# A sort's last piece spread over 15 filter batches, its groups' table by one compare, and two vector products of a graph layer joined

### Which function is being tuned?

```python
def _forward(x, idx_i, idx_j, f_ij, rcut_ij, r_ij, W_in2f_s, W_in2f_v, Wf1, bf1, Wf2, bf2, W1_s, W1_v, W2_s, W2_v):
    ...
    h = shifted_softplus(f_ij @ Wf1 + bf1)
    W = (h @ Wf2 + bf2) * rcut_ij[:, None]
    ...
    agg = jax.ops.segment_sum(x_ij, idx_i, num_segments=n)
    S = agg[:, :2 * F] @ (W1_s / np.sqrt(2 * F))
    V = jnp.einsum('nmi,mc->nci', agg[:, 2 * F:8 * F].reshape(n, 2 * F, 3), W1_v) / np.sqrt(2 * F)
    S = shifted_softplus(S)
    S = S @ (W2_s / np.sqrt(C))
    V = jnp.einsum('nci,cd->ndi', V, W2_v) / np.sqrt(C)
    return jnp.concatenate([S, V.reshape(n, 3 * C)], axis=1)
...
edge_index = jnp.stack([src, dst])
x = x + _L0_gnn_ref(_layernorm(x, axis=-1), src, dst, edge_attr_20, edge_weight, edge_attr_3, ...)
x = x + _L0_ffn_ref(_layernorm(x, axis=-1)[None], L0_ffn_w_up, L0_ffn_w_down)[0]
```

### What does the change do?

The third piece of the sort gets 12 filter steps per ten buckets in place of 8 (60 steps over the piece, 15 batches). The 48 passes of the table go: the partitions each compare their own bucket's first group with all group numbers in one instruction, and a TensorE product with ones adds the partitions up; VectorE copies the result after the third piece. In the node layers the two weights of the vector channels are multiplied with each other once (w12), and each tile's vector channels go through the one product, with the aggregated tile as the stationary operand; the vectors of a batch's first two tiles come ahead of the wait for the softplus. ScalarE then copies only the 128 scalar values of a tile instead of 512.

```diff
@@ sort_and_filter
             pe.wait_ge(starts_ok, 1)
+            nc.tensor.matmul(ps_x[:].rearrange("p k n -> p (k n)")[:, 0:NG], ones_h[:], begun[:], start=True, stop=True)\
+              .then_inc(summed, 1)
...
+            link(nc.vector.tensor_tensor(own_first[:], first[:], ident[:, 0:64], ALU.mult))
+            link(nc.vector.tensor_reduce(own[:, 0:1], own_first[:], AX.X, ALU.add))
+            link(nc.vector.tensor_tensor(own[:, 1:2], const[:, C_TRI + NB:C_TRI + NB + 1], const[:, C_TRI + 1:C_TRI + 2],
+                                         ALU.subtract))
+            nc.vector.tensor_scalar(begun[:], const[:, C_GRP:C_GRP + NG], own[:, 0:1], own[:, 1:2], ALU.is_ge, ALU.mult)
             nc.vector.tensor_copy(blank_i[:], blank_f[:]).then_inc(starts_ok, 1)
...
-                per = (0, 4, 8)[w]
+                per = (0, 4, 12)[w]
...
             link(nc.vector.memset(bkt_f[:], 0.0))
-            with dve.Fori(0, (NB - 1) // 8) as b8:
-                link.enter(b8, 10)
-                for k in range(8):
-                    link(nc.vector.scalar_tensor_tensor(out=bkt_f[:, 1:], in0=const[:, C_GRP:C_GRP + NG],
-                                                        scalar=first[:, ds(8 * b8 + k + 1, 1)], in1=bkt_f[:, 1:],
-                                                        op0=ALU.is_ge, op1=ALU.add))
-                    if k % 2 == 1:
-                        filter_step(steps + 4 * b8 + k // 2, k // 2, steps // 4 + b8)
-                link.leave((NB - 1) // 8)
-            steps += 4 * ((NB - 1) // 8)
+            dve.wait_ge(summed, 2)
+            link(nc.vector.tensor_copy(bkt_f[:, 1:], ps_x[:].rearrange("p k n -> p (k n)")[:, 0:NG]))
@@ node_layers
-        sT = agg[:, :, 0:D].rearrange("p j (k n) -> p j k n", k=4)
+        sT = agg[:, :, 0:P]
...
             pe.wait_ge(scaled, 1)
+            for k in range(2):
+                mm = nc.tensor.transpose(ps_t[:, k * P:(k + 1) * P], w1v[:, k, :], ident)
+            mm.then_inc(joined, 1)
+            pe.wait_ge(scaled, 2)
+            for k in range(2):
+                mm = nc.tensor.matmul(ps_o[:, 0, k * P:(k + 1) * P], w1v_t[:, k, :], w2v[:], start=True, stop=True)
+            mm.then_inc(joined, 1)
+            pe.wait_ge(scaled, 3)
...
                 for k in range(2):
-                    nc.tensor.matmul(ps_1[:, b, 0:P], w1s[:, k, :], agg[:, j, k * D:k * D + P],
-                                     start=(k == 0), stop=(k == 1), skip_group_check=True)
-                for k in range(2):
-                    mm = nc.tensor.matmul(ps_1[:, b, P:], w1v[:, k, :], agg[:, j, k * D + P:(k + 1) * D],
+                    mm = nc.tensor.matmul(ps_1[:, b, 0:P], w1s[:, k, :], agg[:, j, k * D:k * D + P],
                                           start=(k == 0), stop=(k == 1), skip_group_check=True)
                 mm.then_inc(first_ok, 1)
-            def back(i, j):
-
-                t = i * TB
-                pe.wait_ge(x1_ok, ONE + t + (j - 1 if j else 0))
-                for k in range(4):
-                    mm = nc.tensor.matmul(ps_2[:, j % 2, k * P:(k + 1) * P], sT[:, j, k, :],
-                                          (w2s if k == 0 else w2v)[:], start=True, stop=True)
-                mm.then_inc(second_ok, 1)
+            def back_vectors(i, j):
+
+                pe.wait_ge(x1_ok, ONE + i * TB + (j - 1 if j else 0))
+                for c in range(1, 4):
+                    for k in range(2):
+                        nc.tensor.matmul(ps_2[:, j % 2, c * P:(c + 1) * P], agg[:, j, k * D + c * P:k * D + (c + 1) * P],
+                                         w12[:, k, :], start=(k == 0), stop=(k == 1), skip_group_check=True)
+
+            def back_scalars(i, j):
+                nc.tensor.matmul(ps_2[:, j % 2, 0:P], sT[:, j, :], w2s[:], start=True, stop=True,
+                                 skip_group_check=True).then_inc(second_ok, 1)
...
             def batch(i, first, last):
+                pe.wait_ge(x2_ok, ONE + i * TB)
+                for j in range(2):
+                    back_vectors(i, j)
                 pe.wait_ge(sT_ok, ONE + i + 1)
-                pe.wait_ge(x2_ok, ONE + i * TB)
                 for j in range(TB):
-                    back(i, j)
+                    if j >= 2:
+                        back_vectors(i, j)
+                    back_scalars(i, j)
                     if not first:
                         project(i - 1, j)
...
-                nc.scalar.copy(sT[:, j], ps_1[:, j % 2, :].rearrange("p (k n) -> p k n", k=4)).then_inc(vT_ok, 1)
+                nc.scalar.copy(sT[:, j], ps_1[:, j % 2, 0:P]).then_inc(sT_taken, 1)
```

More of the change, by code:

```diff
@@ L144, in sort_and_filter @@
         bkt_f = m.sb("bkt_f", [P, NG + 1])
+        begun = m.sb("begun", [P, NG], BF16)
+        own_first = m.sb("own_first", [P, 64])
+        own = m.sb("own", [P, 2])
         ident = const[:, C_ID:C_ID + P]
@@ L1016, in node_layers @@
         w1v = m.sb("w1v", [P, 2, P])
+        w1v_t = m.sb("w1v_t", [P, 2, P])
+        w12 = m.sb("w12", [P, 2, P])
         w2s = m.sb("w2s", [P, P])
@@ L1058, in node_layers @@
         soft_ok = m.sem("soft_ok")
-        vT_ok = m.primed("vT_ok")
+        joined = m.sem("joined")
+        sT_taken = m.primed("sT_taken")
         sT_ok = m.primed("sT_ok")
@@ L1162, in first_layer @@
                 pe.wait_ge(agg_in[j], 16 * i + 16)
-                pe.wait_ge(vT_ok, ONE + i * TB + (j - 1 if j else 0))
+                pe.wait_ge(sT_taken, ONE + i * TB + (j - 1 if j else 0))
                 for k in range(2):
-                    nc.tensor.matmul(ps_1[:, b, 0:P], w1s[:, k, :], agg[:, j, k * D:k * D + P],
-                                     start=(k == 0), stop=(k == 1), skip_group_check=True)
-                for k in range(2):
-                    mm = nc.tensor.matmul(ps_1[:, b, P:], w1v[:, k, :], agg[:, j, k * D + P:(k + 1) * D],
+                    mm = nc.tensor.matmul(ps_1[:, b, 0:P], w1s[:, k, :], agg[:, j, k * D:k * D + P],
                                           start=(k == 0), stop=(k == 1), skip_group_check=True)
                 mm.then_inc(first_ok, 1)
-            def back(i, j):
-                t = i * TB
-                pe.wait_ge(x1_ok, ONE + t + (j - 1 if j else 0))
-                for k in range(4):
-                    mm = nc.tensor.matmul(ps_2[:, j % 2, k * P:(k + 1) * P], sT[:, j, k, :],
-                                          (w2s if k == 0 else w2v)[:], start=True, stop=True)
-                mm.then_inc(second_ok, 1)
+            def back_vectors(i, j):
[7 more added lines that the diff above has]
+                                 skip_group_check=True).then_inc(second_ok, 1)
             def turn_codes(i, j, parts, ready):
@@ L1213, in batch @@
                         project(i - 1, n)
-                pe.wait_ge(vT_ok, ONE + (i + 1) * TB)
+                pe.wait_ge(sT_taken, ONE + (i + 1) * TB)
                 for j in range(TB):
@@ L1242, in _ @@
             nc.scalar.mul(w1s[:], w1s[:], float(1 / np.sqrt(2 * P)))
+            nc.scalar.mul(w2s[:], w2s[:], float(1 / np.sqrt(P)))
             nc.scalar.mul(w1v[:], w1v[:], float(1 / np.sqrt(2 * P)))
-            nc.scalar.mul(w2s[:], w2s[:], float(1 / np.sqrt(P)))
             nc.scalar.mul(w2v[:], w2v[:], float(1 / np.sqrt(P))).then_inc(scaled, 1)
+            act.wait_ge(joined, 1)
+            nc.scalar.copy(w1v_t[:], ps_t[:, 0:2 * P].rearrange("p (k n) -> p k n", k=2)).then_inc(scaled, 1)
+            act.wait_ge(joined, 2)
+            nc.scalar.copy(w12[:], ps_o[:, 0, 0:2 * P].rearrange("p (k n) -> p k n", k=2)).then_inc(scaled, 1)
             act.wait_ge(ternary, 1)
@@ L1265, in take_first @@
                 act.wait_ge(first_ok, ONE + i * TB + j + 1)
-                nc.scalar.copy(sT[:, j], ps_1[:, j % 2, :].rearrange("p (k n) -> p k n", k=4)).then_inc(vT_ok, 1)
+                nc.scalar.copy(sT[:, j], ps_1[:, j % 2, 0:P]).then_inc(sT_taken, 1)
             def softplus(i):
                 act.wait_ge(sT_ok, ONE + i)
-                act.wait_ge(vT_ok, ONE + (i + 1) * TB)
-                link(nc.scalar.activation(soft[:], sT[:, :, 0, :], ACT.Abs))
+                act.wait_ge(sT_taken, ONE + (i + 1) * TB)
+                link(nc.scalar.activation(soft[:], sT, ACT.Abs))
                 link(nc.scalar.activation(soft[:], soft[:], ACT.Exp, scale=-1.0))
@@ L1366, in batch @@
                 dve.wait_ge(soft_ok, i + 1)
-                nc.vector.scalar_tensor_tensor(out=sT[:, :, 0, :], in0=sT[:, :, 0, :], scalar=0.0, in1=soft[:],
+                nc.vector.scalar_tensor_tensor(out=sT, in0=sT, scalar=0.0, in1=soft[:],
                                                op0=ALU.max, op1=ALU.add).then_inc(sT_ok, 1)
```

### Where does the old version spend its time?

How to read it: one execution, slowest core, us unless ns; L and a number is a source line. 1 busy time by engine, 2 the same in 40 slices (tenths; PEclk the granted TensorE clock), 3 DMA queues, 4 the chain that set the end, 5 groups by cost and what they waited for, 6 DMA issues and landing times. The chain is left out here.

```text
span 5725.2 us, 104182 instructions
## 1 busy us (share of the span) xinstructions
PE 4856.1 (85%) x25138; PEld 3309.6 (58%) x25139; DVE 3876.7 (68%) x7233; ACT 2661.9 (46%) x6623; POOL 3346.1 (58%) x3663
## 2 busy tenths in 40 slices
PE   0789999989999999999999758876777777664998
PEld 0334455547888888888888634442222222264776
DVE  8987566647888888888888667754555555465554
ACT  0677877766666666666666423330000000021333
POOL 1577777766777777767777400007777777533333
PEclk7899999999999999999999878889999999955999
DMA  6555677767777777777777732207777777783776
GB/s 259 219 206 216 243 271 274 277 232 247 250 254 256 249 253 255 251 253 255 251 256 250 238 118 75 75 30 207 208 209 209 209 209 209 164 296 118 134 135 115
DMA packets 412007, 1207.12 MB, mean 211 GB/s; under 512 B 83292, under 2 KB 96816, under 8 KB 411184
## 3 DMA queue, kind: packets, MB, share of 16 engines
q0 software_dynamic: 227488, 725.83, 41.8%
q10 hardware_dynamic: 63360, 234.32, 13.0%
q1 hardware_dynamic: 121104, 246.36, 12.0%
HBM read 819.38 MB, written 386.87 MB: 211 GB/s over the span
## 5 line engine op out<-in xcount | busy, mean ns | idle before, releaser
L1469 POOL DMA_INDIRECT p_got<-table_b,p_index x880 | 837.3, 951 | 912.5 <-ACT p_index L1459 635.1
L831 POOL DMA_INDIRECT p_got<-table_a,p_words x880 | 936.7, 1064 | 562.0 <-DMA p_words<-rows 277.6
L1497 PE MATMUL p_ps_a<-p_got,p_hot 128*128 128x512 f32 x1760 | 832.7, 618 | 310.8 <-DMA p_got<-table_b,p_index 204.8
L368 POOL DMA_INDIRECT rows<-p_stage,p_index x784 | 809.9, 1033 | 414.1 <-issue 347.2
L859 PEld LDWEIGHTS p_ps_a<-p_hot,p_m 128*128 128x128 f32 x5280 | 728.5, 191 | 233.2 <-issue 0.6
L894 ACT ACTIVATE p_hot<-p_hot,p_words 128x128 f32<-128x128 f32 x2640 | 820.0, 389 | 14.8
L392 PE MATMUL p_ps_w<-p_wf,p_h 128*128 128x512 f32 x1568 | 822.5, 606 | 0.0
L944 DVE SCALAR_TENSOR_TENSOR p_sums<-p_sums,edge_keep,p_ps_a 128x1024 f32 x441 | 564.5, 1280 | 349.7 <-PE p_ps_a L862 349.7
L1497 PEld LDWEIGHTS p_ps_a<-p_got,p_hot 128*128 128x128 f32 x1760 | 324.9, 194 | 818.3 <-issue 749.7
L862 PE MATMUL p_ps_a<-p_hot,p_m 128*128 128x128 f32 x5280 | 734.0, 275 | 0.0
L859 PE MATMUL p_ps_a<-p_hot,p_m 128*128 128x128 f32 x5280 | 731.8, 275 | 0.0
(11 more groups left out here) (328 smaller groups left out, 7434.3 us busy)
## 6 DMA issues: line engine op xcount, KB each, us to landing
p_words<-rows ACTq DMA_DIRECT2D x440, 520.0 KB, 4.0
rows<-p_zeros SPq DMA_DIRECT2D x98, 520.0 KB, 2.7
p5b_rows<-moe SPq DMA_DIRECT2D x112, 256.0 KB, 3.4
agg<-p_sums SPq DMA_DIRECT2D x49, 512.0 KB, 4.5
p_agg<-agg SPq DMA_DIRECT2D x49, 512.0 KB, 4.7
p_got<-table_a,p_words POOLq DMA_INDIRECT x880
p_got<-table_b,p_index POOLq DMA_INDIRECT x880, 3.7
p_feat<-in_edges SPq DMA_DIRECT2D x98, 128.0 KB, 2.5
```

The source lines that it names most:

```text
L368: nc.gpsimd.indirect_dma_start(out=io["rows"], out_offset=bass.IndirectOffsetOnAxis(ap=index[:, k, c:c + 1], axis=0), in_=stage[:, k, c, : ...
L831: nc.gpsimd.indirect_dma_start(out=got[:, u, c, :], out_offset=None, in_=io["table_a"], in_offset=bass.IndirectOffsetOnAxis(ap=words[:, u, ...
L1469: nc.gpsimd.indirect_dma_start(out=got[:, k, c, :], out_offset=None, in_=io["table_b"], in_offset=bass.IndirectOffsetOnAxis(ap=index[:, k, ...
L1497: nc.tensor.matmul(ps_a[:, g, :], hot[:, u % 2, c, :], got[:, u, c, :], start=(c % 2 == 0), stop=(c % 2 == 1)).then_inc(spent, 1)
```

### How fast was the old version?

| quantity | value |
|---|---|
| time, median of 3 runs | 5715.06 us (5710.93 to 5718.66) |
| the profiled execution, its own time | 5727.05 us |
| span of the profiled execution | 5725.2 us |
| busy share TensorE / VectorE / ScalarE / GpSimd | 85% / 68% / 46% / 58% |
| scatters of sorted rows, first to last start | 160.3 to 1273.0 us |
| first load of the sorted rows by the next stage | 1290.5 us |
| mean granted TensorE clock | 0.937 |

### Did it help?

Run time went down by 0.57%.

The kernel with the change takes 5682.84 us (median of 5 runs, 5680.80 to 5686.43) against 5715.06 us: a ratio of 0.9943, 95% interval 0.9933 to 0.9954, so 26 to 38 us less.

| mark in the trace (us) | before | after | moved |
|---|---|---|---|
| first scatter of sorted rows | 160.3 | 161.7 | +1.4 |
| last scatter of sorted rows | 1273.0 | 1257.0 | -16.0 |
| last store of the edge sums (end of the unchanged stage between) | 3251.6 | 3233.8 | -17.8 |
| first gather of the second graph layer (end of the node layers) | 3871.7 | 3833.2 | -38.5 |
| end of the span (unchanged stages) | 5725.2 | 5679.1 | -46.1 |

A forecast was written before the change was run, and what follows sets the result against it. The prediction took VectorE to pace the third sort piece and TensorE to bound the node layers' back part. Sort and node layers summed to 5715 - 27 - 15 = 5673 us, between 5645 and 5695 us.

The forecast's parts named there:

- The sort's term: Sort: 29 us saved on slow filter steps, less perhaps 2 us for delayed first filters; together about -27 us.
- the node layers' term: Node layers: a batch shrinks by about 2.5 us; six batches give about -15 us.
- the down part: Node layers, beside the down products: VectorE's wait bounds the gain at 0.78 us per tile, 5.5 us per batch.
- I expect TensorE's pace throughout: Third sort piece: with 12 steps per ten buckets TensorE sets the pace, 75 scatters in 100 us against 66.
- 20 further steps move into the piece and cost what they did: Third sort piece: 20 more filter steps move in at unchanged cost; a later step takes 5.33 us.
- The 40 steps that were slow before: Third sort piece: filter steps of 6.06 us against 5.33 us later; 40 x 0.73 = 29 us saved.
- The table brings little by itself: Sort: the table's 32.4 us of VectorE bring little, since they lay beside filter steps that TensorE paced.
- 2 us had been forecast: Start of the sort: the new compare delays the first filters by perhaps 2 us.
- the back part: Node layers: two tiles' vectors hide in the softplus wait, five pay; it grows by about 3 us per batch.
- The rival, all seven tiles paying for their vectors: Back part 7 us per batch, shorter first layer gives nothing, sort stays VectorE-paced: 5764 us; chance of slower 0.02.

### Why was the prediction right in sign and too large?

The forecast was 5673 us, 42 us less than before: 27 us from the sort and 15 us from the node layers. Measured were 5682.84 us, 32 us less. Run apart, the sort's part brought 12.6 us (5706.40 against 5718.99 us, the kernel before as timed beside these runs) and the node layers' part 18 us (5700.88 against 5718.99 us). The sort's term was over twice what it brought, the node layers' term 3 us too small. The time still fell inside the stated range because the range was wide; that the node layers made up 3 us of the sort's shortfall was luck.

**The main cause.** Two things were gained. In the node layers the vector products of a batch's first two tiles run while TensorE would wait for the softplus, and the down part of a batch is freed of the wide first-layer products: a batch went from 75.1 us to 71.6 us. With only the early start of those two tiles taken back, a batch took 75.1 us and the time was 5718.41 us against 5717.91 us. In the sort VectorE no longer holds up the third piece: GpSimd's wait for rows there fell from 0.14 us to 0.02 us per scatter, and the last scatter started 11 to 16 us earlier. With the table by one compare but the steps of the third piece left as they were the kernel took 5718.30 us, with the steps spread as well 5706.40 us.

**The step that failed: "I expect TensorE's pace throughout".** The forecast took 66 scatters in 100 us for the third piece before and 75 for it after, the rate of a later stretch in which it held TensorE for the pacing engine. With VectorE's burden spread, the piece reached only 71 to 73. GpSimd, which issues the scatters, became the engine that never rests: 1.09 us per scatter and 0.32 us between two. The scatters are that long in good part because VectorE's scans run beside them. With the scans' zeros read from PSUM (the memory that TensorE writes to) in place of SBUF, and otherwise only the copy of the table's result moved, the scatters took 1.01 us in place of 1.10 us, the rate rose to 74 to 75, and the kernel took 5696.75 us, 9.7 us less than with the sort's part alone. The trace of the kernel before had the limit already: in the third piece its scatters took 1.10 us, and with 0.31 us between them that is 1.41 us whoever else is relieved; only the 0.14 us of waiting could go while the scans ran as they did. The later stretch itself was not clearly TensorE's: there too (515 to 640 us of the kernel before) none of 93 gaps between scatters was over 0.4 us; its scatters were shorter, 1.03 us.

**"20 further steps move into the piece and cost what they did."** They cost more: in the piece a step takes four scatters at 1.41 us, 5.6 us, against 5.33 us where they were, so 20 x 0.3 = 6 us of the gain were given back. The 40 steps that were slow before went from 6.16 us (four times 1.54 us, the pace in 285 to 500 us) to 5.64 us, 21 us less. 21 - 6 = 15 us, near the 16 us of the traces and the 12.6 us of the runs.

**The table brings little by itself: right.** With the table by one compare and nothing else the kernel took 5718.30 us against 5718.99 us. Whether TensorE paced the steps beside the table, as the forecast had it, or GpSimd did, stays open. The first scatter started 1.4 us later, where 2 us had been forecast; with the old sort another trace has it 0.9 us later too, so most of this may be variation.

**Node layers: mechanism right, sum too small.** The down part, from the first quantized hidden row to the next softplus's add, was to give at most 5.5 us per batch and gave 6.2 us (28.95 to 22.74 us); the back part, from the softplus's add to the first absolute maximum, was to cost 3 us and cost 2.7 us (18.88 to 21.58 us). That is 3.5 us in place of 2.5 us per batch. The 5.5 us were meant as a bound: VectorE's wait for the down products, 32.0 us, shared over 41 tiles. But the window's edge cut off one batch's first and longest wait, and seven of the tiles were the last batch's, which has no first layer beside it and waited 2.0 us; a batch with one waited 6.9 us, and after the change 1.2 us. So the bound was read too low. In the traces the first batch gives 5.5 us, five more give 3.5 us each, and the last, which has no first layer after it, costs 2.3 us: 20.7 us, against 18 us in the runs. The rival, all seven tiles paying for their vectors, is what the kernel does without the early start: the back part then grows by 5.5 us (24.38 us), where 7 us had been feared, and the down part still gives 5.5 us (28.95 to 23.46 us).

The Trainium skill (SBUF — State Buffer, "Who interferes with whom") says that a VectorE instruction with two SBUF inputs contends with a GpSimd instruction that reads SBUF, and one with at most one SBUF input outside the two-port modes does not. By that rule the scan with its zeros in PSUM leaves the scatter alone, if the scatter, whose row numbers lie in SBUF, counts as such a GpSimd instruction. The run agrees: 1.01 us per scatter in place of 1.10 us on average, and 0.96 us in place of 1.48 us for the scatters that start beside a scan.

### What carries over to other kernels?

When an engine that sets the pace is relieved, the next pace is not that of a quieter stretch: read it from the engines' rows with the load that the new schedule will have beside them, the "issue" gaps of a DMA queue included. Before work is moved to a place with more instructions in sum, look for a wait that it can fill: here the same products gained 18 us in a wait and nothing behind it. Work that is taken off an engine that isn't pacing brings nothing by itself (32 us of VectorE's here), but may free the place that another change needs.

### What did the runs show of the hardware?

A scatter of 128 rows by GpSimd takes 0.96 us where VectorE leaves it alone, but up to 1.86 us while VectorE runs operations with two SBUF inputs. The timelines of GpSimd and of VectorE after the change, 405.6 to 411 us (start, length, what; x2 joins two instructions):

```profile
405.65 0.96 POOL L371 DMA_INDIRECT rows<-p_stage,p_index  x1 [0.30 <-ACT p_stage L501]
406.92 1.35 POOL L371 DMA_INDIRECT rows<-p_stage,p_index  x1 [0.30 <-issue]
408.57 1.86 POOL L371 DMA_INDIRECT rows<-p_stage,p_index  x1 [0.30 <-issue]
410.74 1.13 POOL L371 DMA_INDIRECT rows<-p_stage,p_index  x1 [0.30 <-issue]
```

```profile
405.63 0.81 DVE L643 TENSOR_SCALAR p_sorting<-p_bucket,p_const 128x448 f32<-128x448 f32 x2
406.36 2.19 DVE L648 TENSOR_TENSOR_SCAN p_sorting<-p_sorting,p_before,p_zero 128x448 f32<-128x448 f32 x2
408.46 1.13 DVE L652 TENSOR_TENSOR p_sorting<-p_sorting 128x448 f32<-128x448 f32 x2
409.52 0.20 DVE L655 COPY p_before<-p_sorting 128x1 f32 x2
409.76 1.28 DVE L658 TENSOR_TENSOR p_pos<-p_pos,p_sorting 128x448 f32<-128x448 f32 x2
```

The scatter beside the compares (line 643, one SBUF tensor) has its 0.96 us; the one within the scans takes 1.35 us, and the one that starts within the multiplies 1.86 us. With the zeros in PSUM, both scatters that start within this pair of scans have their 0.96 us (timelines of VectorE and of GpSimd):

```profile
406.10 2.18 DVE L655 TENSOR_TENSOR_SCAN p_sorting<-p_sorting,p_before,p_ps_x 128x448 f32<-128x448 f32 x2
```

```profile
406.61 0.96 POOL L371 DMA_INDIRECT rows<-p_stage,p_index  x1 [0.30 <-issue]
407.88 0.96 POOL L371 DMA_INDIRECT rows<-p_stage,p_index  x1 [0.30 <-issue]
```

So it is over the whole piece (285 to 585 us), counted by what VectorE ran when a scatter started. With the sort's part alone the 22 that started beside a scan took 1.48 us on average; with the zeros in PSUM the 32 that did took 0.96 us, every one of them. On the scans themselves no slowdown showed: they took 1131 ns on average beside longer scatters and 1128 ns with their zeros in PSUM.

Not all operations with two SBUF inputs weigh alike. Beside the multiplies (line 652) the scatters that started took 1.68 us on average, beside the adds into the positions (line 658) 1.05 us. With the scans' zeros in PSUM those beside the multiplies fell to 1.23 us, though the multiplies were the same, so not all of the 1.68 us was theirs. Only the scans' share was shown by a run; that the multiplies stretch the scatters too is read from the timelines and was not tried.
